# Values split two chunks at a time over two PSUM banks, and the small copies of the softmax chain written as reductions

## The edit

ScalarE's rounded part and VectorE's remainder of the values are taken for two chunks at a time, over two neighbouring banks, and the steps of the row sums' chain stand between six pairs instead of twelve chunks. Four lines that copied are now written as a reduction over an axis of length one. In the second layer norm the four square roots on ScalarE are placed between the splits of the feed-forward weights.

```diff
-            def v_hi_use(v, c):
-                act.wait_ge(v_full, v * NCH + (c + 1))
-                nc.scalar.activation(vh[0:CH, c, :], banks[0:CH, V_BANKS[c % len(V_BANKS)], 0:VW],
+            def v_hi_use(v, i):
+                act.wait_ge(v_full, v * VP + (i + 1))
+                two = V_BANKS[i % 2 * 2]
+                nc.scalar.activation(vh[0:CH, 2 * i:2 * i + 2, :], banks[0:CH, two:two + 2, 0:VW],
                                      copy).then_inc(v_hi_done, 1)
...
             hi_part(L_FFN + 1, HID, w3h)
+            layernorm_std(1, 0)
+            layernorm_std(1, 1)
             hi_part(L_FFN + 2, HID, b1_rows, rows=LAST3 + 4)
-            layernorm_std(1)
+            layernorm_std(1, 2)
             hi_part(L_FFN + 3, HID, b3_rows, rows=LAST3 + 4)
+            layernorm_std(1, 3)
...
-            def v_lo_use(v, c):
-                dve.wait_ge(v_hi_done, v * NCH + (c + 1))
-                nc.vector.tensor_tensor(vl[0:CH, c, :], banks[0:CH, V_BANKS[c % len(V_BANKS)], 0:VW], vh[0:CH, c, :].bitcast(F32),
+            def v_lo_use(v, i):
+                dve.wait_ge(v_hi_done, v * VP + (i + 1))
+                two, own = V_BANKS[i % 2 * 2], slice(2 * i, 2 * i + 2)
+                nc.vector.tensor_tensor(vl[0:CH, own, :], banks[0:CH, two:two + 2, 0:VW], vh[0:CH, own, :].bitcast(F32),
                                         ALU.subtract).then_inc(v_done, 1)
...
-                    ins = nc.vector.tensor_copy(all_mx[0:32, q * RB:(q + 1) * RB], quad_mx[q * 32:(q + 1) * 32, :])
+                    ins = nc.vector.tensor_reduce(all_mx[0:32, q * RB:(q + 1) * RB],
+                                                  quad_mx[q * 32:(q + 1) * 32, :].unsqueeze(2), AX.X, ALU.max)
...
-                nc.vector.tensor_copy(spread, row_mx[:, :].unsqueeze(2).to_broadcast([128, RB, 32])).then_inc(max_step, 1)
+                wide = row_mx[:, :].unsqueeze(2).unsqueeze(3).to_broadcast([128, RB, 32, 1])
+                nc.vector.tensor_reduce(spread, wide, AX.X, ALU.max).then_inc(max_step, 1)
...
-                    ins = nc.vector.tensor_copy(all_rs[0:32, q * 2 * RB:(q + 1) * 2 * RB],
-                                                quad_rs[q * 32:(q + 1) * 32, :])
+                    ins = nc.vector.tensor_reduce(all_rs[0:32, q * 2 * RB:(q + 1) * 2 * RB],
+                                                  quad_rs[q * 32:(q + 1) * 32, :].unsqueeze(2), AX.X, ALU.add)
...
-                nc.vector.tensor_copy(turned[:, :].rearrange("p (b n) -> p b n", n=32),
-                                      row_rs[:, :].unsqueeze(2).to_broadcast([128, 2 * RB, 32])).then_inc(sum_step, 1)
+                wide = row_rs[:, :].unsqueeze(2).unsqueeze(3).to_broadcast([128, 2 * RB, 32, 1])
+                nc.vector.tensor_reduce(turned[:, :].rearrange("p (b n) -> p b n", n=32), wide, AX.X,
+                                        ALU.add).then_inc(sum_step, 1)
...
-                between = {5: sums_turn, 6: sums_quads, 7: sums_gather, 8: sums_rows, 9: sums_invert, 10: sums_spread}
-                for c in range(NCH):
-                    v_lo_use(v, c)
-                    if c == 2:
+                between = {2: (sums_turn, sums_quads), 3: (sums_gather, sums_rows), 4: (sums_invert, sums_spread)}
+                for i in range(VP):
+                    v_lo_use(v, i)
+                    if i == 1:
                         row_sum(s, 0)
-                    elif c in between:
-                        between[c](v)
+                    for step in between.get(i, ()):
+                        step(v)
...
-                    elif c >= 4:
-                        pe.wait_ge(v_done, v * NCH + (c - 3))
+                    elif c >= 4 and c % 2 == 0:
+                        pe.wait_ge(v_done, v * VP + (c // 2 - 1))
```

More of the change, by code:

```diff
@@ L72 @@
 V_BANKS = (2, 3, 4, 5)
+VP = NCH // 2
 LN_BANKS = (6, 4, 5, 0, 7)
@@ L550, in take, with layernorm_std @@
                 nc.scalar.activation(dst, src, copy).then_inc(use_hi, 1)
[L552 to L557, removed]
+            def layernorm_std(i, t):
+                act.wait_ge(var_ready, i * NT + t + 1)
+                nc.scalar.activation(std[0:TT, t:t + 1], std[0:TT, t:t + 1], ACT.Sqrt).then_inc(std_ready, 1)
+            for t in range(NT):
+                layernorm_std(0, t)
             hi_part(L_WQ[0], W4, wq_hi[0])
@@ L639, in body @@
                         hi_part(L_SWITCH, W4, wk_hi[:, :])
-                    for c in range(NCH):
-                        v_hi_use(it * 2 + p // 2, c)
+                    for q in range(VP):
+                        v_hi_use(it * 2 + p // 2, q)
                         if p == 2 and then == LAST:
-                            if c == 3:
+                            if q == 1:
                                 split_out(0)
-                            elif c in (8, 11):
-                                hi_part(L_WO + c // 11, W4, wo_hi[c // 11])
-                        if p == 0 or c % CPP != CPP - 1 or then == LAST:
+                            elif q in (4, 5):
+                                hi_part(L_WO + q - 4, W4, wo_hi[q - 4])
+                        if p == 0 or then == LAST:
                             continue
-                        q = c // CPP
                         if then == NEXT_BATCH:
@@ L1104, in v_use @@
                                 f == 0, f == NF - 1)
-                ins.then_inc(v_full, 1)
+                if c % 2 == 1:
+                    ins.then_inc(v_full, 1)
             def values(v, i2, s):
@@ L1128, in scores @@
                     if values is not None and c % BANKC == 0 and j in V_BANKS:
-                        pe.wait_ge(v_done, values * NCH + (NCH - len(V_BANKS) + V_BANKS.index(j) + 1))
+                        pe.wait_ge(v_done, values * VP + (VP - 1 + V_BANKS.index(j) // 2))
                     k = slice(c * CH, (c + 1) * CH)
```

## The computation

```python
q = (layernorm(x) @ wq).reshape(8, 56, 32, 128) / sqrt(128)
k = (ctx @ wk).reshape(8, 1500, 8, 128)
v = (ctx @ wv).reshape(8, 1500, 8, 128)        # 4 query heads share a k and a v
probs = softmax(einsum('bqhd,bkhd->bhqk', q, k))
x = x + tanh(g_xattn) * (einsum('bhqk,bkhd->bqhd', probs, v).reshape(8, 56, 4096) @ wo)
x = x + tanh(g_ffn) * ffn(layernorm(x))        # ffn: three matrices, each with a rank-2 addition
```

## Where the time went without the edit

| what | value |
|---|---|
| median of 3 runs | 1934.25 us (1932.22 to 1939.58) |
| the profiled execution, its span | 1935.74 us, 1934.0 us |
| mean granted TensorE clock | 0.973 |
| TensorE busy | 1830.8 us (95%) |
| VectorE busy | 1455.1 us (75%) |
| ScalarE busy | 855.9 us (44%) |
| GpSimd busy | 832.3 us (43%) |
| TensorE L1052 waiting for VectorE's v_lo L806 | 57.0 us in 28 waits, longest 5.4 us |
| L869 copies | 132, duration min/median/max 151/163/6025 ns |
| L806 v_lo, 125x256 | 384, mean 417 ns |
| L591 v_hi, 125x256 | 384, mean 384 ns |

### Profiler output for the unedited kernel

One profiled execution on the slowest core, in us unless ns is written; L12 is line 12 of the kernel. 1 busy time (PEld: TensorE's weight loads), 2 busy tenths in 40 slices (PEclk: granted clock), 3 DMA queues, 4 the chain that ended last, 5 costly groups with the idle time before them and its releaser, 6 DMA issues.

```text
span 1934.0 us, 31568 instructions
## 1 busy us (share of the span) xinstructions
PE 1830.8 (95%) x11740; PEld 1675.5 (87%) x11740; DVE 1455.1 (75%) x2404; ACT 855.9 (44%) x1312; POOL 832.3 (43%) x462
## 2 busy tenths in 40 slices
PE   7999999999999999998899999999999999998977
PEld 6898998989898989897798989898989899897755
DVE  2268778787878787877679787878787887877456
ACT  3435454444445454445344444544454545443332
POOL 3326354353535353536434353535353635435452
PEclk9999999999999999999899999999999999999988
DMA  4611001010101010102221010101010010102410
GB/s 155 222 44 29 36 21 42 0 64 0 64 0 64 0 64 0 53 1 92 98 82 64 0 64 0 64 0 64 0 60 3 21 42 21 44 1 82 159 50 19
DMA packets 21816, 91.26 MB, mean 47 GB/s; under 512 B 2947, under 2 KB 2947, under 8 KB 19213
## 3 DMA queue, kind: packets, MB, share of 16 engines
q1 hardware_dynamic: 21773, 90.67, 13.5%
HBM read 82.40 MB, written 8.26 MB: 47 GB/s over the span
## 4 chain that ended last, share of the span: by engine, by line
PE 81%; DVE 8%; issue 5%; DMA 2%; ACT 2%; POOL 1%; SPq 0%; DVEq 0%; ACTq 0%
PE banks L1052 23%; PE banks L1053 23%; PE banks L1054 23%; PE banks L1142 8%; PE banks L1144 4%; DVE p_sb L869 3%; DMA stage<-wq 1%; DVE v_lo L806 1%; POOL cx_lo L431 1%; DVE p_sb L877 0%; POOL wv_lo L431 0%; DVE turned L887 0%; DVE mx L814 0%; DMA stage<-wv 0%; ACT v_hi L591 0%
## 5 line engine op out<-in xcount | busy, mean ns | idle before, releaser
L469 POOL TENSOR_TENSOR pt<-p_sb,pt 125x896 fp32r<-125x896 f32 x192 | 419.3, 2184 | 337.0 <-ACT pt L616 337.0
L1052 PE MATMUL banks<-wv_hi,cx_hi 128*125 128x256 f32 x1536 | 432.0, 281 | 2.1 <-DVE v_lo L806 2.1
L1053 PE MATMUL banks<-wv_lo,cx_hi 128*125 128x256 f32 x1536 | 430.7, 280 | 0.0
L1054 PE MATMUL banks<-wv_hi,cx_lo 128*125 128x256 f32 x1536 | 430.1, 280 | 0.0
L1052 PE MATMUL banks<-cx_hi,wk_hi 128*128 128x500 f32 (+1 forms) x832 | 327.3, 393 | 8.8 <-ACT w_sb L605 4.8
L1053 PE MATMUL banks<-cx_lo,wk_hi 128*128 128x500 f32 (+1 forms) x832 | 325.1, 391 | 0.0
L1054 PE MATMUL banks<-cx_hi,wk_lo 128*128 128x500 f32 (+1 forms) x832 | 325.0, 391 | 0.0
L431 POOL TENSOR_TENSOR cx_lo<-stage,cx_hi 128x1000 fp32r<-128x1000 f32 (+2 forms) x105 | 266.2, 2565 | 56.8 <-ACT cx_hi L545 47.5
L1052 PEld LDWEIGHTS banks<-wv_hi,cx_hi 128*125 128x125 f32 x1536 | 285.0, 186 | 4.5 <-DVE v_lo L806 2.7
L475 POOL TENSOR_TENSOR w_sb<-w_sb 128x224 f32<-128x224 f32 x64 | 42.6, 666 | 568.2 <-ACT w_sb L605 568.2
L1053 PEld LDWEIGHTS banks<-wv_lo,cx_hi 128*125 128x125 f32 x1536 | 284.7, 185 | 1.3
(11 more groups left out here) (146 smaller groups left out, 3580.0 us busy)
## 6 DMA issues: line engine op xcount, KB each, us to landing
stage<-ctx SPq DMA_DIRECT2D x96, 500.0 KB, 4.4
stage<-wq SPq DMA_DIRECT2D x8, 1024.0 KB
stage<-wo SPq DMA_DIRECT2D x8, 1024.0 KB
q_dram<-qo SPq DMA_DIRECT2D x4, 896.0 KB, 8.0
o_dram<-qo SPq DMA_DIRECT2D x4, 896.0 KB, 3.5
qo<-q_dram SPq DMA_DIRECT2D x4, 896.0 KB, 4.7
qo<-o_dram SPq DMA_DIRECT2D x4, 896.0 KB, 5.8
stage<-wk SPq DMA_DIRECT2D x2, 1024.0 KB
```

The lines of the kernel that those rows point to most:

```text
L469: nc.gpsimd.tensor_tensor(third_of(pt_lo, j), third(j), third_of(pt_hi, j).bitcast(F32), ALU.subtract).then_inc(p_lo_done, 1)
L1052: nc.tensor.matmul(dst, ah, bh, start=first, stop=False)
L1053: nc.tensor.matmul(dst, ah, bl, start=False, stop=False)
L1054: return nc.tensor.matmul(dst, al, bh, start=False, stop=last)
```

## Expected

TensorE was taken to bound the kernel in the batch loop, hardly waiting outside one place. 1934 - 77 (stall) + 5 (coarser handover) - 3 (layer norm) = 1859 us, between 1843 and 1884.

## Measured

Faster: a run takes 4.4% less time than it did.

| | before | after |
|---|---|---|
| median | 1933.24 us (1926.48 to 1939.58, 4 runs) | 1848.19 us (1846.18 to 1849.82, 4 runs) |
| span of the profiled execution | 1934.0 us | 1845.8 us |
| mean granted TensorE clock | 0.973 | 0.989 |
| TensorE busy | 1830.8 us (95%) | 1793.0 us (97%) |
| TensorE waiting for VectorE's v_lo | 57.0 us in 28 waits | 2.8 us in 3 waits |

The ratio is 0.956 with a 95% interval of 0.9526 to 0.9594: 85 us less. The two profiled spans differ by 88.2 us, of which 80.1 us lie ahead of the loop's end and 8.1 us behind it.

The account below looks back on a forecast made before the run.

Parts of the forecast that it names:

- The cause: Second head pair's values stage: four 32x14 copies cannot run beside GpSimd, taking 8.60 us instead of 0.65; reductions can.
- the waits' term: Batch loop: TensorE's waits for the values' remainders, 57.0 us in total, should go.
- the clock's: Batch loop: TensorE's clock, granted at 0.66 behind the wait, gives back 1.9 us a batch, 28 us in 15.
- the coarser handover: Values in pairs: third pair's remainder lands at worst 0.3 us late, 32 times; 5 us counted as loss.
- The layer norm: Last layer norm: square roots no longer stand behind a load, 3 us saved.
- the stall's term: Batch loop: waits and lost clock given back, 85 us by totals, 73 us by the batch shown; 77 taken.

## Afterwards

### Why the prediction was right, and where its sizes were off

**The cause.** The prediction said that four small copies of VectorE, 32x14 each, could not run beside GpSimd's run of context remainders, took 8.60 us for 0.65 in each of 15 batches, and so made TensorE wait and its clock fall. The runs show it from both sides. With these four copies alone written as reductions the kernel took 1867.95 us against 1926.69 us on the same chip; with them alone put back to copies in the kernel after it took 1913.15 us against 1848.19 us (0.9926 and 0.956 of the kernel before on the chip of each); and with the copies kept but GpSimd's instructions cut from 1000 columns to 8 it took 1853.63 us against 1926.69 us, with 0.68 us for the four. The main cause of the 85 us is therefore this: VectorE's copies between SBUF tiles, held by GpSimd for 8.60 us in a batch, no longer stand in front of the values' remainders that TensorE waits for; as reductions they take 0.66 us. About 59 us came with the one line of the four 32x14 copies.

**Why a reduction is not held.** Beside GpSimd's run of context remainders the four copies took 8.60 us, four maxima with two SBUF inputs 8.61 us, and four reductions 0.66 us. The Trainium skill, page SBUF — State Buffer, section "SBUF: two separate sides", states that GpSimd and VectorE share a pair of ports as an exclusive lock, which a VectorE instruction in a two-port mode or with two SBUF inputs needs, and section "Who interferes with whom" that a reduction on trn2 never contends. The traces agree with both, by the three durations just given; which ports an instruction used, no trace here shows.

**The other copies.** The prediction priced the change as if the four 32x14 copies, which gather the row sums, were the only ones held. Before, it nearly was (apart from one 128x448 copy of 8.60 us in the last batch, and from 256 copies of 32x7 with a mean of 196 ns for a median of 160); but with those four alone written as reductions, the next copy of the chain, of 128x448, took some 3.13 us for 0.39 in 14 of the batches, and TensorE's waits for the keys' remainders rose from 2.9 us in 2 to 10.7 us in 16. With all four lines as reductions, on another chip, the loop ended at 1701.8 us instead of 1713.7: 12 us more, which belong to the same cause. The prediction's total held since the change had them all; its account left this out.

**The size of the stall's cost.** A batch was priced at 4.9 us: 2.95 us of waiting and 1.9 us of lost clock. From the start of the context part behind GpSimd's first gap to its start a batch later pass 102.78 us in the kernel before (499.59 to 602.37 us) and 97.57 us in the kernel after (575.36 to 672.93 us), 5.2 us less: TensorE's idle time fell from 3.14 us to none and its busy time by 2.07 us. For the whole loop 77 us were taken, between 73 (one batch's 4.9 us times 15) and 85 (57.0 us of waits and 28 us of clock). Measured is 80.1 us. Windows over the loop of the kernel before, and then of the kernel after (PE, PEld, DVE, ACT, POOL busy, granted clock, DMA):

```profile
0.00:1781.60 1781.60, 1701.49 (x11207) 1578.91 (x11208) 1373.04 (x2318) 805.58 (x1250) 771.46 (x433) 0.98 0.13 45
```

```profile
0.00:1701.50 1701.50, 1665.87 (x11206) 1548.26 (x11207) 1242.24 (x2126) 782.88 (x1058) 773.32 (x432) 0.99 0.14 47
```

TensorE's idle time there fell by 44.5 us (80.1 to 35.6) and its busy time, for the same matmuls, by 35.6 us. So by the totals the waits' term was too large (57.0) and the clock's too small (28), and that 77 came near 80.1 is in part luck. The waits for the values' remainders fell by 54.2 us, but 8.9 us of that came back in the last batch, as a single wait for a subtraction of 9.8 us where 0.9 us had been. What the clock alone gives back can be estimated from the mean granted clocks: 1934.0 x 0.027 = 52 us before and 1845.8 x 0.011 = 20 us after, so 32 us, some 5 us of them in the tail (152.4 x 0.09 against 144.3 x 0.06). That leaves 27 us for the loop, about 9 us short of the 35.6 us by which the busy time fell; what makes up these 9 us is open.

**The pairs.** 5 us were counted against the change for the coarser handover, at worst 0.3 us in 32 stages. This step failed: in the batch of the kernel after that was read, the third pair's remainder runs from 569.35 us behind its row sum and TensorE does not wait for it. With single chunks and all else equal in the loop, on one chip, the loop ended at 1701.8 us against 1702.4 with pairs. Beyond those 0.6 us pairs cost nothing and bring nothing. On ScalarE they save (832.8 us busy against 858.0 us with single chunks), off the path. Only while the four were still copies did pairs matter: with pairs the four copies took 5.6 us and not 8.6, since GpSimd's run had its gap earlier.

**The layer norm.** 3 us were counted for the square roots that no longer stand behind a load; measured are 4.3 us (two kernels that differ in this and in the pairs, on one chip) to 8.1 us (before and after). The five profiled kernels with the old order have a tail of 150.8 to 152.8 us, the three profiled runs with the new order 144.3 to 147.1 us; no run varied the order alone. Before, ScalarE's first square root stood behind a load of a weight that it had waited 5.88 us for. ScalarE's timeline in the kernel before, and then in the kernel after:

```profile
1854.31 1.35 ACT L545 ACTIVATE k_hi<-stage 68x1376 fp32r<-68x1376 f32 x1 [5.88 <-DMA stage<-b]
1855.68 1.28 ACT L555 ACT_TABLE_LOAD   x1
1856.97 0.20 ACT L555 ACTIVATE std<-std 112x1 f32<-112x1 f32 x1
```

```profile
1768.50 1.28 ACT L556 ACT_TABLE_LOAD   x1
1772.21 0.20 ACT L556 ACTIVATE std<-std 112x1 f32<-112x1 f32 x1 [2.43 <-DVE std L766]
1775.01 0.20 ACT L556 ACTIVATE std<-std 112x1 f32<-112x1 f32 x1 [2.60 <-DVE std L766]
```

The table is loaded ahead of time and the first square root follows VectorE at once: VectorE idled 5.03 us for it before and 0.27 us after. The prediction took only a part of this idle time.

**The sum.** 1859 us were predicted and 1848.19 measured, inside the range, 11 us below its centre: the pairs' 5 us were not there, the tail gave some 1 to 5 us more, and the stall's term was 3 us short by the spans, which differ by 88 us where the medians differ by 85.

### What to carry to other kernels

When a tiny VectorE instruction has a mean far above its median, look at what GpSimd does at that time: if it ends when a run of GpSimd ends, its own size is not the question, and a form with one SBUF input that is a reduction runs beside GpSimd at the same price (154 ns against 163 ns here). A larger reduction can cost more than the copy it replaces (620 ns against 394 ns for 128x448). Change all instructions of that kind in the chain at once, since a repaired one lets the next arrive earlier in the same run, and count elementwise instructions with two SBUF inputs among them. A wait of 2.95 us in front of TensorE came here with 1.9 us of lost clock: price both.

### What the runs showed of the hardware that was not expected

- A held VectorE instruction is not let in between two GpSimd instructions that follow back to back. It waited for the end of the whole run, through two further instructions of 2.3 us in the kernel before and one in the kernel after with the four put back to copies, and got in at the first gap, of 0.31 to 0.35 us, in which GpSimd waited for ScalarE: 6.03 us for one 32x14 copy in the kernel before, 2.91 us in the other.
- An elementwise product of two SBUF tiles, 128x224 and 0.38 us by its median, took 8.03 us beside two GpSimd instructions of 4.7 us, and cost TensorE 9.8 us once. This is still in the kernel.
- A copy of 128x448 from SBUF to SBUF takes 394 ns and the reduction of the same elements 620 ns, but for 128x224 both take 386 ns. So a copy was faster than a reduction for one shape only; the first is laid out as 14 and the second as 7 blocks of 32. The Trainium skill, page VectorE: DVE Perf Modes, section "Mode 2×_2P — use both read ports for one tensor", states that a single-source instruction between SBUF tiles can deliver two float32 results a cycle by splitting its outermost dimension in halves, and asks that this dimension be even, or odd and equal for source and destination. That 14 is even and 7 is odd fits the times of the two copies, but whether the copy in 7 blocks meets the second condition, no run here shows. The 0.23 us that the reduction costs more brought no wait of TensorE for it that the profile shows.
